# Second layer: the products of the last 64 inner rows run over 128 rows with zeros, and the masks are spread by fp32r products of 128 rows

## The diff under test

The high and low parts of the mixed chunk 5, `mh` and `ml`, get zeros in rows 64 to 127 once, and `down_a` and `down` multiply all 128 rows of chunk 5. (`ch` and `cl` share their buffers with the full chunks; their rows 64 to 127 hold an earlier chunk's numbers, and the weights there are zeros.) `cT` and the constant `sel` become fp32r with 128 rows, zeros behind the first 22; `sel` is loaded as float32 into the unused part of `yo` and copied once by ScalarE.

```diff
-        cT = m.sb("cT", [NC1, G], BF16)
-        sel = m.sb("sel", [NC1, N_SEL1 * P], BF16)
+        cT = m.sb("cT", [P, G], F32R)
+        sel = m.sb("sel", [P, N_SEL1 * P], F32R)
+        sel_f = yo[:, 1:SUB, :].rearrange("p b d -> p (b d)")[:, 0:N_SEL1 * P]
...
-        def w(o, n=P, c=0):
-            return wh[r(c), o:o + n], wl[r(c), o:o + n]
+        def w(o, n=P):
+            return wh[:, o:o + n], wl[:, o:o + n]
...
                     if isinstance(t, int) and t == 0:
                         sp.wait_ge(mask_made, 1)
+                        sp.wait_ge(sel_made, 1)
...
-                sp.dma_start(sel[:, :], A["sel_1"]).then_inc(idx_in, 16)
+                sp.dma_start(sel_f, A["sel_1"]).then_inc(idx_in, 16)
...
-                    if i == 0 and isinstance(g, int) and g == 0:
-                        pe.wait_ge(idx_in, 32)
+                    if i == SPREADS[0] and isinstance(g, int) and g == 0:
+                        pe.wait_ge(sel_made, 1)
...
-                    part = (ch[r(c), c % 2, :], cl[r(c), c % 2, :]) if i == 0 else (mh[r(c), c, :], ml[r(c), c, :])
-                    mm3(pe, pa[:, i, :], w(W1_BLK + c * BLK1 + 2 * D + 2 * P, P, c), part,
+                    if c == C1 - 1 and isinstance(t, int) and t == 0:
+                        pe.wait_ge(rest_zero, 3)
+                    part = (ch[:, c % 2, :], cl[:, c % 2, :]) if i == 0 else (mh[:, c, :], ml[:, c, :])
+                    mm3(pe, pa[:, i, :], w(W1_BLK + c * BLK1 + 2 * D + 2 * P), part,
                         c == 0, c == C1 - 1).then_inc((a0_done, a1_done)[i], 1)
...
-                        last = mm3(pe, out(b), (tokens(mh[r(c), c, :], b), tokens(ml[r(c), c, :], b)),
-                                   w(W1_BLK + c * BLK1 + 2 * D + 3 * P, D, c), c == 0 and b % 2 == 0, False)
+                        last = mm3(pe, out(b), (tokens(mh[:, c, :], b), tokens(ml[:, c, :], b)),
+                                   w(W1_BLK + c * BLK1 + 2 * D + 3 * P, D), c == 0 and b % 2 == 0, False)
...
-                    nc.scalar.copy(cT[:, :], turned).then_inc(turned_copied, 1)
+                    if isinstance(g, int) and g == 0:
+                        act.wait_ge(rest_zero, 3)
+                    nc.scalar.copy(cT[0:NC1, :], turned).then_inc(turned_copied, 1)
...
                 scale(1, 0)
+                act.wait_ge(idx_in, 32)
+                nc.scalar.copy(sel[:, :], sel_f).then_inc(sel_made, 1)
                 scale(1, 1)
...
                 V.memset(vt[:, :, :], 0.0).then_inc(prepared, 1)
+                for part in (mh[HALF:P, C1 - 1, :], ml[HALF:P, C1 - 1, :], cT[:, :]):
+                    V.memset(part.bitcast(F32), 0.0).then_inc(rest_zero, 1)
...
-    sel_1 = np.zeros((NC1, N_SEL1, P), np.float32)
+    sel_1 = np.zeros((P, N_SEL1, P), np.float32)
...
-            "sel_1": sel_1.reshape(NC1, -1).astype(bf16)}
+            "sel_1": sel_1.reshape(P, -1)}
```

More of the change, by code:

```diff
@@ L1158, in phase_3 @@
              "rows_in places_made scaled summed combined x1_stored x_turned").split())
+        rest_zero, sel_made = m.sem("rest_zero"), m.sem("sel_made")
         y_in = [m.sem(f"y_in{n}") for n in range(2)]
         x_v, x1_v, out_v = (A[n].rearrange("(b p) d -> p b d", p=P) for n in ("x", "x1", "out"))
-        def w(o, n=P, c=0):
-            return wh[r(c), o:o + n], wl[r(c), o:o + n]
+        def w(o, n=P):
+            return wh[:, o:o + n], wl[:, o:o + n]
         def r(c):
```

## What the kernel has to compute

```
NUM_EXPERTS = 8; TOP_K = 2; LORA_ALPHA = 2.0
D_MODEL = 256; D_HIDDEN = 704
gate_logits = jnp.einsum('bsd,ed->bse', x, gate_w)
topw, sel = jax.lax.top_k(gate_logits, TOP_K)
topw = jax.nn.softmax(topw.astype(jnp.float32), axis=1)
base_up = xt @ w_up.T
base_gate = xt @ w_gate.T
for e in range(NUM_EXPERTS):
    c = jnp.sum(jnp.where(sf == e, wf, 0.0), axis=1)
    lo_up = LORA_ALPHA * (xt @ up_A[e].T @ up_B[e].T)
    lo_gate = LORA_ALPHA * (xt @ gate_A[e].T @ gate_B[e].T)
    h_e = jax.nn.silu(base_up + lo_up) * (base_gate + lo_gate)
    ch = c[:, None] * h_e
    mixed_h = mixed_h + ch
    lora_down = lora_down + LORA_ALPHA * (ch @ down_A[e].T @ down_B[e].T)
out = mixed_h @ w_down.T + lora_down
```

## Where the time went without the edit

| what | before |
|---|---|
| median of 3 runs | 1269.45 us |
| the profiled execution | 1269.02 us, span 1267.2 us |
| TensorE matmuls busy, of the span | 1162.5 us (92%), 5842 instructions |
| VectorE / ScalarE / GpSimd busy | 700.3 / 442.5 / 436.5 us |
| second layer, distance of one group from the next (932.77 to 997.29 us) | 64.52 us: PE 64.52, DVE 45.14, ACT 27.42, POOL 25.78, granted clock 1.00 |
| same, 997.29 to 1061.73 us | 64.44 us: PE 64.44, DVE 45.17, ACT 27.58, POOL 25.46, granted clock 1.00 |
| first group of the second layer (739.00 to 803.65 us) | 64.65 us: PE 55.87, granted clock 0.90 |
| last stretch (1190.54 to 1267.20 us) | 76.66 us: PE 66.59 |
| start to start of matmuls of one form, clock 1.00 | 0.23 us at 512 columns, 0.12 us at 256 |

### One profiled run, no edit

The page is one execution under the profiler, slowest core; times in us unless marked ns, Lnnn a source line. Parts: engine busy times, 40 slices in busy tenths (PEclk is TensorE's granted clock), DMA queues, the critical chain, the costliest instruction groups (busy, mean ns, idle before and its releaser), DMA issues. The chain is left out here.

```text
span 1267.2 us, 18534 instructions
## 1 busy us (share of the span) xinstructions
PE 1162.5 (92%) x5842; PEld 947.9 (75%) x5842; DVE 700.3 (55%) x1533; ACT 442.5 (35%) x871; POOL 436.5 (34%) x454
## 2 busy tenths in 40 slices
PE   6999999999999994699994468999999999999997
PEld 4787878787877773699994346787878787878776
DVE  4436363535444365566663246667676758575653
ACT  4332323232322321344442134343443434352421
POOL 0223132222223230677761234343334343422232
PEclk9999999999999996699997679999999999999999
DMA  5010110000001000455552211121202020201010
GB/s 206 0 48 15 38 31 24 27 25 25 25 25 30 19 13 17 132 150 152 152 148 79 67 62 38 34 67 34 68 29 70 25 74 25 72 20 34 1 34 17
DMA packets 52234, 68.22 MB, mean 54 GB/s; under 512 B 5820, under 2 KB 44498, under 8 KB 52050
## 3 DMA queue, kind: packets, MB, share of 16 engines
q1 hardware_dynamic: 45649, 49.65, 12.2%
q0 software_dynamic: 6528, 17.83, 5.2%
HBM read 45.45 MB, written 22.02 MB: 53 GB/s over the span
## 5 line engine op out<-in xcount | busy, mean ns | idle before, releaser
L825 POOL TENSOR_TENSOR p_hl<-p_s,p_hh 128x512 fp32r<-128x512 f32 x64 | 84.1, 1314 | 350.8 <-ACT p_hh L583 350.8
L674 DVE TENSOR_TENSOR p_s<-p_s,p_pair 128x512 f32<-128x512 f32 x64 | 43.9, 686 | 151.2 <-ACT p_s L578 150.1
L1822 POOL TENSOR_TENSOR p_cl<-p_s,p_ch 128x512 fp32r<-128x512 f32 (+1 forms) x48 | 68.5, 1427 | 169.1 <-ACT p_ch L1536 169.0
L578 ACT ACTIVATE p_s<-p_pair 128x512 f32<-128x512 f32 x64 | 38.3, 598 | 233.7 <-PE p_pair L108 233.7
L1682 DVE TENSOR_TENSOR p_s<-p_s,p_pair 128x512 f32<-128x512 f32 (+1 forms) x96 | 65.2, 684 | 93.6 <-ACT p_s L1531 90.3
L1822 POOL TENSOR_TENSOR p_ml<-p_mx,p_mh 128x512 fp32r<-128x512 f32 (+1 forms) x48 | 66.4, 1386 | 111.7 <-ACT p_mh L1541 111.7
L106 PE MATMUL p_pair<-w_xl,w_wh 128*128 128x512 f32 x256 | 102.3, 400 | 0.1
L107 PE MATMUL p_pair<-w_xh,w_wl 128*128 128x512 f32 x256 | 101.1, 395 | 0.0
L108 PE MATMUL p_pair<-w_xh,w_wh 128*128 128x512 f32 x256 | 101.1, 395 | 0.0
L1531 ACT ACTIVATE p_s<-p_pair 128x512 f32<-128x512 f32 (+1 forms) x96 | 57.2, 596 | 107.1 <-PE p_pair L108 106.5
L1843 POOL DMA_INDIRECT w_xraw<-y,p_places x64 | 65.9, 1030 | 77.7 <-DVE p_xc L1637 64.5
(11 more groups left out here) (321 smaller groups left out, 3229.6 us busy)
## 6 DMA issues: line engine op xcount, KB each, us to landing
y<-p_yb SPq DMA_DIRECT2D x72, 128.0 KB, 2.2
p_stage<-w SPq DMA_DIRECT2D x36, 121.5 KB, 2.4
w_xraw<-xT SPq DMA_DIRECT2D x8, 512.0 KB, 3.9
h<-p_rows SPq DMA_DIRECT2D x8, 512.0 KB, 3.2
p_xc<-x SPq DMA_DIRECT2D x8, 512.0 KB, 4.4
x<-p_xc SPq DMA_DIRECT2D x8, 512.0 KB, 3.0
p_yo<-x SPq DMA_DIRECT2D x8, 512.0 KB, 3.9
out<-p_yo SPq DMA_DIRECT2D x8, 512.0 KB, 3.0
```

The lines of the kernel that those rows point to most:

```text
L578: nc.scalar.activation(s[:, c % 2, :], pair[c % 2][0][:, :], ACT.Silu).then_inc(s_done, 1)
L674: nc.vector.tensor_tensor(s[:, c % 2, :], s[:, c % 2, :], pair[c % 2][1][:, :], ALU.mult).then_inc(h_done, 1)
L825: nc.gpsimd.tensor_tensor(hl[:, c % RING, :], s[:, c % 2, :], hh[:, c % RING, :], ALU.subtract).then_inc(h_lo, 1)
L1822: nc.gpsimd.tensor_tensor(out, a, b, ALU.subtract).then_inc(sem, 1)
```

## Forecast, written ahead of the run

TensorE was taken to bound the second layer's steady groups. Seven groups at 2.2 us (15.4), 0.6 for the first group and 0.3 for the last stretch, summed as 16, minus 0.8, gave 1254.0 us, range 1250.5 to 1259.0.

## Timing with the edit

Run time went down by 1.2%.

The changed kernel took 1253.93 us (median of 4 runs, 1252.80 to 1254.78) against 1269.53 us (median of 4) of the kernel before: 15.6 us less. The ratio is 0.9877, with a 95% interval of 0.9865 to 0.9889.

What follows compares the result with a forecast made beforehand.

Steps and rivals of the forecast that it cites:

- What bounds the kernel, and what can change: Second layer's steady groups: TensorE's matmuls fill all 64.5 us; matmuls and columns stay, so only distances of starts can change.
- What a switch costs: Each change of the rows in use: about 0.1 us going in, 0.2 coming out; 0.98 in place of 0.68 around a spread.
- The sum per group: Per steady group of the second layer: switches worth 2.45 us, about 0.2 us of it lost; 2.2 us saved.
- the first pair of spreads with the 64-row product behind it: In each steady group, removing the switches of this stretch was to save 0.58 us.
- the 0.2 us lost ahead of the first spread: Per steady group, about 0.2 us of the saving lost, as the first spread still waits for the copy of cT.
- The first group and the last stretch: Second layer's ends: 0.6 us saved by the first group's spreads, 0.3 in the last stretch, where TensorE waits for others.
- The start: The larger constant, its copy and the zeros fall into waits of the start, costing at most 0.8 us.
- The rival: Steady groups: fuller rows cost granted clock, 62.3 us becomes 65.4, kernel 1276 us; chance of any slower result 0.03.
- The total: Whole kernel: 16 us less, minus 0.8, giving 1254.0 us; faster by over 0.2% was given 0.93.

## Review

### Why the prediction was right, and where its terms were off

The kernel became 15.6 us faster (1269.53 to 1253.93 us) because the products of 22 rows (the spreads, which bring the masks to 128 partitions) and of 64 rows (the last chunk of the inner width) no longer interrupt TensorE's stream of 128-row products. TensorE is full in the second layer's steady groups of 512 tokens, 64.5 us for 320 matmuls at a granted clock of 1.00, so each gap that goes shortens the kernel. Over five groups the distance from group to group fell from 64.50 to 62.25 us, with the same number of matmuls; 22 to 24 steps from start to start per group, all at a change of rows, are 0.07 to 0.12 us shorter, and they account for all of it within 0.05 us. For the spreads the rows were separated from the type: with the spreads in bf16 but still over 128 rows a group stayed at 62.21 us; with the spreads in fp32r but over 22 rows it rose to 63.81. The 64-row products changed in their rows alone; with them put back it rose to 63.79.

- **What bounds the kernel, and what can change.** It was said that TensorE bounds the groups, and that only the distances of the starts can change. Right: 5842 matmuls before and after, TensorE busy 16.9 us less, the span 14.9 us less.
- **What a switch costs.** It was said that each change of the rows in use costs about 0.1 us going in and 0.2 coming out. Right: the three steps around a single spread went from 0.98 to 0.69 us. At each such change the weight load starts with its own matmul, among 128-row fp32r products 0.22 us ahead of it. That this causes the delay isn't shown: a bf16 spread of 128 rows had the late load and lost nothing. The prediction named rows and left the type beside them ("with 128 rows and fp32r throughout"); only the runs told them apart.
- **The sum per group.** 2.45 us of switches less 0.2 of waiting was said, 2.25 was measured on average. Here two terms were off and nearly cancelled. The 0.58 us given for the first pair of spreads with the 64-row product behind it already held about 0.1 us of the wait for ScalarE's copy of the masks; in the profile it gained 0.25 us in the group where the wait stayed and 0.45 in the one behind it. And the 0.2 us lost ahead of the first spread was charged to every group, but in the profiled execution one of the five groups had that wait, before and after (62.44 us after). In the four others the first spread came 0.32 or 0.33 us behind the matmul ahead of it before, and 0.23 after. One of them was as long all the same (62.37 against 62.15, 62.18 and 62.12 us), by a pause of 0.22 us at 861 us that the kernel before has as well.
- **The first group and the last stretch.** 0.6 us was forecast for the first group's spreads; the stretch that holds them grew by 0.64 us instead (54.37 to 55.01). It is full of waits and runs at a granted clock of 0.76. In four more kernels, whose work there differs by no more than the spreads, its length went with the clock: 53.2 us at 0.80 (two kernels), 54.8 at 0.76, 55.8 at 0.75. So no gain could be seen in it. For the last stretch 0.3 us was forecast, too little; 3.17 us less was measured there, of which the last full group's switches account for 2.28 and 0.9 is left. The switches behind that group became 0.9 us shorter too (the 64-row products of the last group: 0.18 us at 1244 to 1245 and 0.74 at 1258 to 1261 us in the kernel before), and what else changed there cancelled.
- **The start.** Up to 0.8 us was set aside for the larger constant, its copy and the zeros. The layer's first mark came 1.17 us later, but 1.0 of it was there before the first changed instruction, so the start cost about 0.2. That point lay anywhere from 683.8 to 685.7 us in the six kernels, whose first layer is the same.
- **The rival.** The strongest way to a slower end was that the fuller rows would cost granted clock. The clock stayed at 1.00 in every steady group.
- **The total.** The terms as written add up to 15.4 + 0.6 + 0.3 = 16.3 us, not 16; less 0.8 that is 1254 us all the same. That 1254.0 met 1253.93 us is in part luck: in the profiled executions the seven steady groups gave 15.8 us (5 x 2.25, 2.31 and 2.28), the last stretch 0.9 more, and the first group's stretch and the start took back 0.64 and 1.17, of which 1.0 lay ahead of the first changed instruction.

The two parts gain less apart than together: the wider last chunk alone gave 1.15 us per group, the wider spreads alone 0.71, both 2.25. The missing 0.4 us is the size of the switches between a 64-row product and a 22-row spread side by side.

### What to carry to other kernels

Where TensorE is full, look at the distances of the starts and not at the durations: a single matmul over fewer rows in a stream of 128-row matmuls lost 0.3 us (bf16) or 0.4 us (fp32r) here on top of its own time, more than the 0.23 us of a whole matmul of 512 columns. Padding the few rows with zeros, once, made them cost the same as any other. Count the stretches of other rows and not the matmuls in them: neighbours of 22 and of 64 rows share one stretch; and keep the narrower type if it is already there, as it is the rows that count.

### What the runs showed that was not expected

- A bf16 spread of 128 rows between fp32r matmuls went at the usual pace (three steps in 0.69 us), though its own load started only together with its matmul.
- The four bf16 transposes of the expert columns kept their switch although they run over 128 rows: in the kernel after, the steps into them, over all four of them and behind them are 0.32, 0.32 and 0.34 us. The rows:

```profile
927.66 0.39 PE L108 MATMUL p_pair<-p_uh,w_wh 128*128 128x512 f32 x1
927.98 0.39 PE L1310 MATMUL p_pf<-w_ident,p_c 128*22 128x128 bf16 x4
928.30 0.50 PE L106 MATMUL p_pa<-p_ml,w_wh 128*128 128x512 f32 x1
928.64 0.40 PE L107 MATMUL p_pa<-p_mh,w_wl 128*128 128x512 f32 x1
```

  The type alone is not the reason, as the bf16 spread shows, nor are few columns: the router's matmuls of 16 and 8 columns over 128 rows start every 0.23 us (910.00, 910.23, 910.46 and 910.69 us in the kernel after). Whether it is the transposing, the 22 columns, or the type and the few columns together, was not tried.
